# A twelve-layer decoder on eight cores: first loads split and reordered, context masks made later, new turns

## The chip, the cores and the metric

The kernel runs on all 8 cores of one Trainium2 chip. Each core has five engines that run at once and wait for each other by semaphores: TensorE (PE in the profile, with its weight loads as PEld), VectorE (DVE), ScalarE (ACT), GpSimd (POOL) and SyncE (SP), which here issues every transfer. The metric is the time in microseconds (us) of the slowest core, as a median of several runs. The core that is profiled is the slowest one of its execution.

## The reference

The input is x, 16 sequences of 256 tokens by 128 channels, with a context of 64 tokens for each. Twelve layers follow, in four rounds of self-attention, cross-attention to the context and a feed-forward block, each with a layer norm ahead of it and a residual sum behind:

```python
x = x + _L0_attn_ref(_layernorm(x, axis=-1), ...)            # L0a: causal, 4 segments of 64, 16 heads of 8
x = x + _L0_xattn_ref(_layernorm(x, axis=-1), ctx_1024, ...) # L0x: 256 queries, 64 context keys
x = x + _L0_ffn_ref(_layernorm(x, axis=-1), ...)             # L0f: 16 experts, each takes its best 32 tokens
x = x + _L1_attn_ref(...)                                    # L1a: one head, causal
x = x + _L1_xattn_ref(_layernorm(x, axis=-1), ctx_1024, mask_BxS2_bf0, ...)  # L1x: with a key mask
...                                                          # L1f quantized, L2a, L2x, L2f (8 experts), L3a
x = x + _L3_xattn_ref(...)                                   # L3x
x = x + _L3_ffn_ref(...)                                     # L3f: four low-rank experts, one chosen
```

Only L1x uses the mask of the context. Biases of several layers are kept as three bf16 parts, whose sum is added by a matmul.

## The kernel before, in words

Each core takes two sequences. They are the two streams, 0 and 1, with buffers and PSUM banks of their own, and both pass through the same twelve layers. For each engine there is one Python generator per stream that records that stream's instructions; every `yield` ends a turn. VectorE and GpSimd have a third generator, number 2, with the setup work. The order in which an engine executes is written out by hand: a string of digits for each engine in the table `ORDER` says whose turn comes next. An engine executes strictly in that order, so an instruction that waits holds up all that stands behind it on its engine, of the other stream too.

```python
            for n in ORDER[kind]:
                next(programs[int(n)], END)
```

SP issues all loads at the start, in the order of the program. The weights lie in one big buffer and are loaded by groups, each with a semaphore of its own. The first group, `base`, holds the identity (needed by the first transpose), the causal masks of L0a, and two tables for the routing of L0f (`count`, `spread`, `slot`). Then comes one load of all bias rows (1,024 columns), then the weights of L0a, the `heads` tables that spread queries and keys over the heads, x of stream 1 and the context of stream 0 (four small loads: `ctx`, `ctxT`, `mask_row_u8`, `mask_col_u8`).

The opening of a stream runs so: VectorE takes the statistics of x (lines 142 to 145), GpSimd the reciprocal root (173), VectorE the normalized x (159, `xn`), TensorE transposes it (240), ScalarE copies it out (254, `xnT`), TensorE projects queries and keys (337, 352). These are split into two f16 parts: ScalarE makes the high part (417, 425), VectorE the low part (444 of the queries, 453 of the keys, both into `scratch`). TensorE spreads them over the heads (361, 362), ScalarE copies these operands (429, 432), TensorE makes the values with their bias (205, 207), and then the first scores, four units of which VectorE takes the maxima (488 to 499, 621). From the maxima `nm` is made (626, 627), turned (506) and added to the queries (631). The second scores (521 to 530), their exponentials (580), the values (543) and the output (555, 645, 398, 404) end in the residual sum (649).

Setup on VectorE, the third generator: memsets, casts of identity, masks and `spread`, the split of the first 256 bias columns into three parts (2031 to 2034), later the scaling of weights of two layers, the split of the other 768 columns, and constants of L3f. GpSimd's third generator takes a root for L3f (1980) and quantizes the weights of L1f (1986 to 1990). The masks of the context are scaled to -1e30 at lines 1839 and 1840, right behind the first norm of a stream and in the same turn as what follows it.

## Time and profile before

| what | value |
| --- | --- |
| median of 3 runs | 417.28 us (417.13 to 417.40) |
| the profiled execution | 417.7 us |
| span of its slowest core (core 5) | 415.1 us |
| spans of the eight cores | 410.8 to 415.1 us |
| mean granted TensorE clock of the cores | 0.841 to 0.865 of full speed |
| PE busy | 333.1 us (80%) |
| DVE busy | 226.5 us (55%) |
| ACT busy | 188.2 us (45%) |
| POOL busy | 34.5 us (8%) |
| chain that ended last | PE 60%, DVE 21%, ACT 10%, issue 4% |
| loads | 18.14 MB, nearly all in the first seventh of the span |

The profiled execution's own time is 2.6 us longer than its span. TensorE is the busiest engine, but no single line holds more than 7% of the chain: the two streams alternate between engines, and what costs is the time in which both wait. In several slices of the page its granted clock is between 0.5 and 0.7 of full speed.

### The profile page before, as it was taken

To read this page: it belongs to the slowest core of one execution; us is meant where nothing else is said; L and a number is where in the kernel's file an instruction comes from. 1 tells how busy PE (TensorE), PEld (TensorE's weight loads), DVE (VectorE), ACT (ScalarE), POOL (GpSimd) and SP (SyncE) were. 2 spreads that over 40 slices of the span, in tenths; PEclk is the share of its full clock that TensorE was granted. 3 is DMA by queue.
4 is the path that set the end of the run, shared out by engine and by line. 5 is a ranking of instruction groups with operands and counts; after the bars stand their busy time and mean duration, and the time that the engine had idled before them with its cause. 6 is when DMAs were issued, how large, how long until landed. Compare 5 with 4: busy or idle time off the path is not lost.

```text
span 415.1 us, 6522 instructions; the slowest of 8 cores (410.8 to 415.1 us)
## 1 busy us (share of the span) xinstructions
PE 333.1 (80%) x2570; PEld 225.5 (54%) x2570; DVE 226.5 (55%) x642; ACT 188.2 (45%) x452; POOL 34.5 (8%) x54
## 2 busy tenths in 40 slices
PE   0798876989887779848778889999998498887865
PEld 0555443446374446415427679999996243554443
DVE  6563657456545484485796572432217980166453
ACT  1222233242443434489598368546453247543410
POOL 3004810000000010000100100000000000010020
PEclk9999995589997595956976999999999756897955
DMA  7999482000000000000000000000000000000000
GB/s 184 300 339 322 136 320 87 0 3 2 0 2 2 0 2 2 0 1 2 0 0 2 1 2 0 2 0 2 2 0 2 1 2 1 2 2 0 2 0 25
DMA packets 4077, 18.14 MB, mean 44 GB/s; under 512 B 1360, under 2 KB 2384, under 8 KB 3664
## 3 DMA queue, kind: packets, MB, share of 16 engines
q1 hardware_dynamic: 4048, 17.74, 13.5%
q8 instruction: 20, 0.33, 0.3%
q14 instruction: 9, 0.07, 0.1%
HBM read 17.47 MB, written 0.26 MB: 43 GB/s over the span
## 4 chain that ended last, share of the span: by engine, by line
PE 60%; DVE 21%; ACT 10%; issue 4%; DMA 1%; SPq 1%; POOL 1%; POOLq 0%; DVEq 0%; ACTq 0%
PE ps L1433 7%; PE ps L1446 7%; DVE negm L621 5%; PE ps L543 5%; PE ps L527 4%; ACT e L700 3%; PE ps L903 2%; PE ps L1264 2%; DVE negm L716 2%; PE ps L1255 2%; PE ps L1116 2%; PE ps L506 2%; DMA mask_col_u<-in_mask_col 1%; PE ps L555 1%; PE ps L493 1%
## 5 line engine op out<-in xcount | busy, mean ns | idle before, releaser
L173 POOL TENSOR_TENSOR rstd<-mv,neg_half 128x2 f32<-128x2 f32 x24 | 17.1, 713 | 351.7 <-DVE mv L145 316.9
L621 DVE TENSOR_REDUCE negm<-ps 128x8 f32<-128x512 f32 (+2 forms) x48 | 37.4, 815 | 7.6 <-PE ps L499 2.7
L1474 ACT ACTIVATE scratch<-ps,weights_sb 128x256 f32<-128x256 f32 x64 | 26.0, 477 | 21.6 <-PE ps L1446 21.4
L1433 PE MATMUL ps<-weights_sb,scratch 128*128 128x128 f32 x256 | 33.1, 278 | 0.0
L1433 PEld LDWEIGHTS ps<-weights_sb,scratch 128*128 128x128 f32 x256 | 32.0, 191 | 1.3 <-DVE x_sb L1510 0.5
L1446 PE MATMUL ps<-xnT,weights_sb 128*128 128x256 f32 x128 | 31.3, 384 | 0.0
L580 ACT ACTIVATE e<-ps 128x512 f32<-128x512 f32 (+1 forms) x40 | 19.6, 534 | 23.4 <-PE ps L527 12.9
L700 ACT ACTIVATE e<-ps,negm 128x256 f32<-128x256 f32 x64 | 29.4, 486 | 1.6 <-DVE negm L716 1.4
L527 PE MATMUL ps<-operands 32*64 32x256 f16 (+2 forms) x192 | 24.8, 348 | 5.3 <-DVE operands L631 2.6
L1510 DVE SCALAR_TENSOR_TENSOR x_sb<-ps,gate,x_sb 128x128 f32<-128x128 f32 x32 | 9.7, 345 | 30.4 <-PE ps L1435 30.4
L1446 PEld LDWEIGHTS ps<-xnT,weights_sb 128*128 128x128 f32 x128 | 22.9, 190 | 2.5
L493 PE MATMUL ps<-operands 32*128 32x64 f16 (+2 forms) x288 | 19.8, 231 | 4.8 <-DVE operands L449 2.6
L716 DVE TENSOR_REDUCE negm<-ps 128x4 f32<-128x1024 f32 x16 | 19.3, 1220 | 6.2 <-PE ps L681 6.1
L240 PE MATMUL ps<-weights_sb,xn 128*128 128x128 f32 x48 | 11.6, 328 | 11.3 <-DVE xn L159 10.3
L254 ACT ACTIVATE xnT<-ps 128x256 f32<-128x256 f32 x22 | 8.4, 384 | 26.9 <-PE ps L240 26.8
L159 DVE TENSOR_SCALAR xn<-x_sb,mv,rstd 128x128 f32<-128x128 f32 x48 | 14.5, 343 | 8.5 <-POOL rstd L173 8.4
L493 PEld LDWEIGHTS ps<-operands 32*128 32x128 f16 (+1 forms) x288 | 12.3, 103 | 11.7 <-issue 5.3
L527 PEld LDWEIGHTS ps<-operands 32*64 32x64 f16 (+1 forms) x192 | 8.4, 121 | 18.7 <-ACT e L580 7.0
L506 PE MATMUL ps<-ident_h,nm 128*128 128x128 f16 (+1 forms) x72 | 9.1, 303 | 8.6 <-DVE nm L627 8.6
L681 PE MATMUL ps<-operands 32*128 32x256 f16 x64 | 8.0, 354 | 9.5 <-ACT e L700 7.0
L240 PEld LDWEIGHTS ps<-weights_sb,xn 128*128 128x128 f32 x48 | 5.5, 158 | 15.6 <-DMA weights_sb<-in_weights 7.4
L700 ACT ACTIVATION_READ_ACCUMULATOR e<-ps,negm 128x1 f32 x64 | 14.0, 218 | 0.0
(342 smaller groups left out, 732.6 us busy)
## 6 DMA issues: line engine op xcount, KB each, us to landing
weights_sb<-in_weights SPq DMA_DIRECT2D x1, 6536.0 KB, 25.6
weights_sb<-in_weights SPq DMA_DIRECT2D x1, 4116.0 KB, 15.2
weights_sb<-in_weights SPq DMA_DIRECT2D x1, 1890.0 KB, 30.9
weights_sb<-in_weights SPq DMA_DIRECT2D x6, 257.5 KB, 7.6
weights_sb<-in_raw SPq DMA_DIRECT2D x1, 706.0 KB, 5.3
weights_sb<-in_raw SPq DMA_DIRECT2D x1, 512.0 KB, 7.4
heads<-in_heads SPq DMA_DIRECT2D x1, 512.0 KB, 9.3
weights_sb<-in_weights SPq DMA_DIRECT2D x1, 402.0 KB, 6.1
```

Source lines behind the costliest of these rows:

```text
L173: nc.gpsimd.tensor_tensor(S.rstd[:], S.mv[:, 0:TILES, 1], K.neg_half[:], ALU.pow).then_inc(S.G.sem, S.G.hit(L, "rstd"))
L493: ins = nc.tensor.matmul(out, S.qop[r, g * nq + t * P:][:, 0:mq], S.kop[r, g * nk:(g + 1) * nk], start=L != "L0a", stop=L not in ("L0a", " ...
L506: ins = nc.tensor.transpose(S.misc_h[:, g * nq + t * P:][:, 0:mq], S.nm[0:mq, t, g], K.ident_h[0:mq, 0:mq])
L527: ins = nc.tensor.matmul(out, S.kop[r, g * nk + k * P:][:, 0:mk], S.qop[r, g * nq:(g + 1) * nq], start=L != "L0a", stop=L != "L0a")
L543: ins = nc.tensor.matmul(out, values, S.probs((n * SLOTS + j) * kt + k)[:, i * nq:(i + 1) * nq], start=k == 0, stop=k == kt - 1)
L580: nc.scalar.activation(S.probs(u)[:, 0:cols], scores, ACT.Exp, bias=bias, scale=scale)\
L621: nc.vector.tensor_reduce(out, scores, X, ALU.max, negate=True).then_inc(V.sem, V.hit(L, "max", u))
L700: ins = nc.scalar.activation(S.e[:, bank, n * SEQ:(n + 1) * SEQ], S.bank(bank)[:, n * SEQ:(n + 1) * SEQ], ACT.Exp, bias=S.negm[:, t, g, j: ...
L716: nc.vector.tensor_reduce(out, scores, X, ALU.max, negate=True).then_inc(V.sem, V.hit(L, "max", u))
L1433: nc.tensor.matmul(out, S.scratch[:, (e % 2) * 1024 + c * SEQ + t * P:][:, 0:P], W(L, "w2")[:, (e * MOE_C + c) * P:][:, 0:P], start=c == 0 ...
L1446: ins = nc.tensor.matmul(S.bank(n % 3)[:, c * SEQ:(c + 1) * SEQ], W(L, "w1")[:, e * MOE_H + (2 * i + c) * P:][:, 0:P], S.xnT[:], start=Tru ...
L1474: ins = nc.scalar.activation(S.scratch[:, (e % 2) * 1024 + (2 * i + c) * SEQ:][:, 0:SEQ], S.bank(n % 3)[:, c * SEQ:(c + 1) * SEQ], ACT.Gel ...
```

## The change

Four things are edited. (1) `base` is cut into a small `base` (259 columns instead of 804) and a group `tables` (545 columns), which is loaded later, behind the context of stream 1. (2) The bias rows are loaded in two parts: the first 256 columns now behind `L0a` and `heads` instead of ahead of them, the other 768 behind `tables`; each split waits for its own load, and the cast of `spread` waits for `tables`. (3) The masks of the context are made in a turn of their own when a stream enters L0x, and TensorE, which until now relied on VectorE's wait, waits for the context itself. (4) All four strings of `ORDER` are new, from the first layer to the last; the casts of the setup are now two turns. TensorE waits for `sim2` at the start of L0f.

```diff
 GROUPS = {
-    "base": [("ident", 128), ("guard", 1), ("slot", 1), ("part", 2), ("mask_qk", 64), ("mask_kq", 64),
-             ("count", 32), ("spread", 512)],
+    "base": [("ident", 128), ("guard", 1), ("part", 2), ("mask_qk", 64), ("mask_kq", 64)],
+    "tables": [("slot", 1), ("count", 32), ("spread", 512)],
...
+    if L == "L0x":
+        pe.wait_ge(S.context_loaded, 16 * 4)
     pe.wait_ge(V.sem, V.at(before, "x"))
...
+    K.prepared(pe, "sim2")
     pe.wait_ge(A.sem, A.at(before, "xnT"))
...
     gpsimd=(
-        "01000111000222222222221112220001110000001111110000000111111100011100011100011100011100110011"
+        "01000111000222211122222222220001110001110001110000000111111100011100011100011100011100110011"
...
-                if kind == "vector":
-                    eng.wait_ge(context_loaded[n], 16 * 4)
-                    prepared(eng, "blank")
-                    nc.vector.tensor_scalar(S.mask_row[:], S.mask_row_u8[:], BIG, None, ALU.mult)
-                    link(nc.vector.tensor_scalar(S.mask_col[:], S.mask_col_u8[:], BIG, None, ALU.mult))
                 before = "start"
                 for L in LAYERS:
+                    if kind == "vector" and L == "L0x":
+                        eng.wait_ge(S.context_loaded, 16 * 4)
+                        prepared(eng, "blank")
+                        nc.vector.tensor_scalar(S.mask_row[:], S.mask_row_u8[:], BIG, None, ALU.mult)
+                        link(nc.vector.tensor_scalar(S.mask_col[:], S.mask_col_u8[:], BIG, None, ALU.mult))
+                        yield
...
                 load_weights("base")
-                sp.dma_start(stage[:, 0:RAW_ROWS], raw[:, 0:RAW_ROWS]).then_inc(rows_loaded, 16)
                 load_weights("L0a")
                 sp.dma_start(K.heads[:], heads).then_inc(heads_ready, 16)
+                sp.dma_start(stage[:, 0:FIRST_BIASES], raw[:, 0:FIRST_BIASES]).then_inc(rows_loaded, 16)
                 load_x(1)
                 load_context(0)
                 load_weights("L0x")
                 load_context(1)
+                load_weights("tables")
+                sp.dma_start(stage[:, FIRST_BIASES:RAW_ROWS], raw[:, FIRST_BIASES:RAW_ROWS]).then_inc(K.more_rows_loaded, 16)
...
-    nc.vector.tensor_copy(K.ident_bf[:], K.ident)
-    K.prepares("vector", nc.vector.tensor_copy(K.spread_bf[:], K.w("base", "spread")), "ident")
+    K.prepares("vector", nc.vector.tensor_copy(K.ident_bf[:], K.ident), "ident")
+    yield
     dve.wait_ge(rows_loaded, 16)
     split(0, 0, FIRST_BIASES)
     yield
+    K.loaded(dve, "tables")
+    nc.vector.tensor_copy(K.spread_bf[:], K.w("base", "spread"))
+    yield
     K.loaded(dve, "L3f")
...
+    dve.wait_ge(K.more_rows_loaded, 16)
     split(1, FIRST_BIASES, BIASES - FIRST_BIASES)
```

The lines of the changed kernel are 2 to 13 higher than those of before. How the new strings move the work is shown at three places. The names end in the stream's number.

The first is VectorE in the opening of L0a: the end of the first bias split, the statistics of stream 1, the masks, and the low parts of stream 0's queries and keys (444, 453), in the kernel before.

```order
L2034 SCALAR_TENSOR_TENSOR biases<-weights_sb 128x256
L142 BN_STATS stats_1<-x_sb 128x6 x2
L145 BN_AGGR mv_1<-stats_1 128x2 x2
L1839 TENSOR_SCALAR mask_row_0<-mask_row_u8_0 128x64
L1840 TENSOR_SCALAR mask_col_0<-mask_col_u8_0 128x1
L444 SCALAR_TENSOR_TENSOR scratch_0<-ps_0,weights_sb,scratch_0 128x64
L453 SCALAR_TENSOR_TENSOR scratch_0<-ps_0,weights_sb,scratch_0 128x64
L159 TENSOR_SCALAR xn_1<-x_sb,mv_1,rstd_1 128x128 x2
```

In the changed kernel the low part of stream 0's queries (448) comes right behind its normalized x.

```order
L161 TENSOR_SCALAR xn_0<-x_sb,mv_0,rstd_0 128x128 x2
L448 SCALAR_TENSOR_TENSOR scratch_0<-ps_0,weights_sb,scratch_0 128x64
L2069 CAST ident_h<-weights_sb 128x128
L2071 CAST mask_qk<-weights_sb 128x256
L2071 CAST mask_kq<-weights_sb 128x128
L2072 CAST ident_bf<-weights_sb 128x128
L457 SCALAR_TENSOR_TENSOR scratch_0<-ps_0,weights_sb,scratch_0 128x64
L2040 CAST weights_sb<-weights_sb 128x256
L2041 SCALAR_TENSOR_TENSOR weights_sb<-weights_sb 128x256
L2042 CAST weights_sb<-weights_sb 128x256
L2043 SCALAR_TENSOR_TENSOR biases<-weights_sb 128x256
L144 BN_STATS stats_1<-x_sb 128x6 x2
```

The masks are gone from here; the low parts stand ahead of the bias split, but the four casts of the setup now stand between them, behind the queries' low part instead of ahead of it.

The second place is VectorE in the later part of L0a: the split of the other 768 bias columns (2031 to 2034), the maxima of stream 1 (621) and the output of stream 0 (644, 645), before.

```order
L2031 CAST weights_sb<-weights_sb 128x768
L2032 SCALAR_TENSOR_TENSOR weights_sb<-weights_sb 128x768
L2033 CAST weights_sb<-weights_sb 128x768
L2034 SCALAR_TENSOR_TENSOR biases<-weights_sb 128x768
L215 COPY vstack_1<-ps_1 64x8x8 x2
L621 TENSOR_REDUCE negm_1<-ps_1 64x4
L644 RECIPROCAL rden_0<-ps_0 64x16
L645 TENSOR_TENSOR on_0<-ps_0,rden_0 64x128
```

And in the changed kernel:

```order
L625 TENSOR_REDUCE negm_1<-ps_1 64x4 x2
L2040 CAST weights_sb<-weights_sb 128x768
L2041 SCALAR_TENSOR_TENSOR weights_sb<-weights_sb 128x768
L2042 CAST weights_sb<-weights_sb 128x768
L2043 SCALAR_TENSOR_TENSOR biases<-weights_sb 128x768
L630 TENSOR_SCALAR nm_1<-negm_1 64x16
L631 SCALAR_TENSOR_TENSOR nm_1<-negm_1,nm_1 64x16
L648 RECIPROCAL rden_0<-ps_0 64x16
L649 TENSOR_TENSOR on_0<-ps_0,rden_0 64x128
```

The big split now stands behind all maxima of stream 1, and between them and `nm_1`, which is made of them; stream 0's output stands behind both, where before only one of the maxima stood between the split and it.

The third place is GpSimd at the passage from L0a to L0x: the root for L3f, the quantization of L1f's weights and the reciprocal root of stream 1's norm (173), before.

```order
L1980 TENSOR_TENSOR tmp<-tmp,half4 128x4
L1986 TENSOR_SCALAR weights_sb<-weights_sb 128x512
L1988 TENSOR_SCALAR weights_sb<-weights_sb 128x512
L1990 TENSOR_SCALAR w1q<-weights_sb 128x512
L1986 TENSOR_SCALAR weights_sb<-weights_sb 128x512
L1988 TENSOR_SCALAR weights_sb<-weights_sb 128x512
L1990 TENSOR_SCALAR w2q<-weights_sb 128x512
L1986 TENSOR_SCALAR weights_sb<-weights_sb 128x4
L1988 TENSOR_SCALAR weights_sb<-weights_sb 128x4
L1990 TENSOR_SCALAR b1q<-weights_sb 128x4
L1986 TENSOR_SCALAR weights_sb<-weights_sb 1x128
L173 TENSOR_TENSOR rstd_1<-mv_1,neg_half 128x2
```

In the changed kernel:

```order
L1989 TENSOR_TENSOR tmp<-tmp,half4 128x4
L1995 TENSOR_SCALAR weights_sb<-weights_sb 128x512
L1997 TENSOR_SCALAR weights_sb<-weights_sb 128x512
L1999 TENSOR_SCALAR w1q<-weights_sb 128x512
L175 TENSOR_TENSOR rstd_1<-mv_1,neg_half 128x2
L1995 TENSOR_SCALAR weights_sb<-weights_sb 128x512
```

Stream 1's reciprocal root was behind ten of the quantization's twelve instructions and is now behind three of them.

## Rows read from the trace of the kernel before

**Rows 1.** The chain of waits, opening; start us, length us, what.

```profile
7.01 6.04 DMA mask_col_u<-in_mask_col
```

**Rows 2.** SP's loads; start us, us, engine, line, operation, output, input.

```profile
2.08 0.43 SPq L1892 DMA_DIRECT2D weights_sb<-in_weights  x1
...
10.43 0.43 SPq L1911 DMA_DIRECT2D weights_sb<-in_raw  x1
```

**Rows 3.** The page's loads; line, count, KB, us to landing.

```profile
weights_sb<-in_weights SPq DMA_DIRECT2D x1, 402.0 KB, 6.1
...
weights_sb<-in_raw SPq DMA_DIRECT2D x1, 706.0 KB, 5.3
```

**Rows 4.** Timeline of VectorE, opening; start us, us, operation, [idle, releaser].

```profile
5.04 0.49 DVE L142 BATCH_NORM_STATS2 stats<-x_sb 128x6 f32<-128x128 f32 x2
...
7.27 0.23 DVE L2060 CAST ident_h<-weights_sb 128x128 f16<-128x128 f32 x1
...
9.08 0.29 DVE L2031 CAST weights_sb<-weights_sb 128x256 bf16<-128x256 f32 x1 [0.78 <-DMA weights_sb<-in_raw]
...
10.26 0.48 DVE L2034 SCALAR_TENSOR_TENSOR biases<-weights_sb 128x256 bf16<-128x256 bf16 x1
...
13.07 0.21 DVE L1839 TENSOR_SCALAR mask_row<-mask_row_u 128x64 bf16<-128x64 uint8 x1
...
13.38 0.28 DVE L444 SCALAR_TENSOR_TENSOR scratch<-ps,weights_sb,scratch 128x64 f16<-128x64 f32 x1
...
16.94 0.42 DVE L621 TENSOR_REDUCE negm<-ps 64x4 f32<-64x256 f32 x1 [0.57 <-PE ps L499]
...
17.85 0.42 DVE L621 TENSOR_REDUCE negm<-ps 64x4 f32<-64x256 f32 x1 [0.49 <-PE ps L499]
```

**Rows 5.** Timeline of TensorE and ScalarE, opening.

```profile
8.10 0.39 ACT L254 ACTIVATE xnT<-ps 128x256 f32<-128x256 f32 x1 [6.09 <-PE ps L240]
...
10.44 0.69 PE L337 MATMUL ps<-xnT,weights_sb 128*128 128x64 f32 x2 [2.38 <-DMA weights_sb<-in_weights]
...
11.17 0.31 ACT L417 ACTIVATE scratch<-ps,weights_sb 128x64 f16<-128x64 f32 x1 [2.69 <-PE ps L337]
...
15.32 0.48 PE L205 MATMUL ps<-weights_sb,xnT 128*64 128x64 f32 x4
```

**Rows 6.** Timeline of TensorE and VectorE, later part of L0a.

```profile
21.59 0.29 PE L521 MATMUL ps<-mask_kq,ident_bf 128*128 128x128 bf16 x1
...
22.09 0.54 DVE L2031 CAST weights_sb<-weights_sb 128x768 bf16<-128x768 f32 x1
...
24.32 1.02 DVE L2034 SCALAR_TENSOR_TENSOR biases<-weights_sb 128x768 bf16<-128x768 bf16 x1
...
31.55 0.28 DVE L649 TENSOR_TENSOR x_sb<-ps,x_sb 64x128 f32<-64x128 f32 x1 [0.49 <-PE ps L405]
...
33.72 0.29 PE L521 MATMUL ps<-mask_kq,ident_bf 128*128 128x128 bf16 x1
```

**Rows 7.** Timeline of GpSimd and VectorE, L0x.

```profile
38.64 1.94 POOL L1986 TENSOR_SCALAR weights_sb<-weights_sb 128x512 f32<-128x512 f32 x1
...
42.68 0.62 POOL L1990 TENSOR_SCALAR w1q<-weights_sb 128x512 bf16<-128x512 f32 x1
...
43.28 2.48 DVE L621 TENSOR_REDUCE negm<-ps 128x8 f32<-128x512 f32 x4 [0.76 <-PE ps L493]
...
51.71 0.67 DVE L159 TENSOR_SCALAR xn<-x_sb,mv,rstd 128x128 f32<-128x128 f32 x2 [0.20 <-POOL rstd L173]
```

**Rows 8.** Timeline of TensorE: first and last of nine groups of stream 1.

```profile
43.60 0.66 PE L543 MATMUL ps<-e,vstack 128*32 128x64 f32 x16
...
54.45 0.57 PE L240 MATMUL ps<-weights_sb,xn 128*128 128x128 f32 x2
```

**Rows 9.** Stretch: us, busy PE, PEld, DVE, ACT, POOL, clock, DMA; first gather.

```profile
60.00:70.00 10.00, 5.60 (x58) 3.24 (x54) 7.84 (x27) 3.12 (x7) 0.71 (x1) 0.58 0.51 163
...
77.30 3.78 PE L882 MATMUL ps<-e,xn 128*128 128x512 f32 x4
```

41 lines of the change are left out of this document (22 added, 19 removed).

## The prediction

> **What bounds the kernel now.** I read the page first (busy shares, granted clock by slice), then the chain of waits of the first 80 us, then the timelines of the opening, of the passage from L0a to L0x, and the busy time by stretch. The page shows TensorE busy for 80% of the span and no other engine for more than 55%, so what costs is the time in which both streams wait for something other than TensorE, and the stretches at the lower clock. The reader should see three things. First, the opening is bound by loads. Stream 0's transposed input is there at 8.10 + 0.39 = 8.49 us, but its projection starts at 10.44 and waited for a load [rows 5]. The low part of its queries starts at 13.38, right behind the masks (13.07) [rows 4], which waited for the last small load of the context, issued at 7.01 and landed 6.04 later [rows 1], although the high part had been ready at 11.17 + 0.31 = 11.48 [rows 5]. Second, from then on each engine is a queue: what a stream wins is passed on only if the other stream's instructions do not stand ahead of it. Third, around 60 to 70 us TensorE is busy for only 5.60 of 10 us and its granted clock is 0.58 of full speed, a mix of its two levels [rows 9]: stream 0 routes tokens there in a long row of small VectorE steps, and stream 1's cross-attention is all that fills TensorE.
>
> **The change part by part.** All sums are made against the profiled execution, 417.7 us (span 415.1), which is 0.4 above the median of 417.28.
>
> The loads. L0a's weights were the fourth load, issued at 2.08 [rows 2], with 128 (x) + 402 + 512 KB ahead of them. They now stand behind 128 + 130 KB, 515 KB with their own 257. In before, x and `base`, 530 KB together, had landed when the casts that need `base` began, at 7.27 [rows 4]; the page's 6.1 us for that load fits [rows 3]. So I take 7.3 for L0a's weights, which is ahead of 8.49: the projection starts at 8.5, 1.9 us earlier. `heads` then ends at 1,027 KB; the first 1,042 KB of before were there at 9.08 [rows 4], so it is not late either. `tables` takes the place in SP's queue where the 706 KB load stood, at 10.43 [rows 2], and the loads behind it are issued two issues of 0.43 us later. The 706 KB took 5.3 us [rows 3], which gives 15.7 as a late bound; the early bound is that it is never waited for.
>
> The Trainium skill speaks against splitting loads (DMA: Bandwidth & Descriptors, section Rules for kernel authors): many small transfers should be coalesced, as below some 64 KB mostly overhead is paid. The pieces here are 128 KB and more, and the rows price the split at two issues of 0.43 us in a queue that nobody waits for at that point. By the rule at its hardest the split alone would give back a part of the 1.9 us; by the rows nothing.
>
> The masks. Without their wait the queries' low part follows the high part. That one began 0.73 us behind the projection and took 0.31 [rows 5], so the low part starts at 8.5 + 0.73 + 0.31, about 9.6 instead of 13.38: 3.8 us earlier. The masks themselves, two small operations of 0.3 us together, now stand in the passage to L0x; stream 0's lie in the wait for GpSimd's root and cost nothing, stream 1's stand ahead of stream 0's maxima (0.3 us, counted below).
>
> What is late next. (a) The four casts ran from 7.27 on while VectorE had nothing else [rows 4]; now they wait behind the queries' low part and delay the keys' low part. Four of 0.23 make 0.9 us: keys' low part at 10.8, done at 11.1. (b) The first bias split, 9.08 to 10.26 + 0.48 = 1.66 us [rows 4], was long done when the values wanted it; now it starts at 11.1 and ends at 12.75, and the values with it: 12.8 instead of 15.32 [rows 5], 2.5 earlier. (c) The first maximum was taken at 16.94 [rows 4]. Now stream 1's whole norm stands ahead of it on VectorE; stream 0's took 5.04 to 7.27, 2.2 us with its pass through GpSimd [rows 4]; then the cast of `spread` and the copy of the values, half a us each. That makes 15.9, only 1.0 earlier, and if `tables` lands at its late bound 0.7 of it goes too. (d) The other three maxima stand behind both low parts of stream 1. From the normalized input at 15.0 the chain is 1.2 to the copied transpose, one unit of scores of stream 0 that TensorE has ahead (0.91, the distance of two maxima [rows 4]), 0.73 + 0.31, so 18.2; the two low parts and three maxima of 0.42 end near 20.1. In before they ended at about 20.2. Stream 0's gain of 3.8 us is gone there. (e) TensorE now has four first-score units of stream 1, 4 x 0.91 = 3.6 us, ahead of stream 0's second scores, which began at 21.59 [rows 6]: they slip by about 3. (f) The big split, 22.09 to 24.32 + 1.02 = 3.25 us [rows 6], used to run while stream 0's second scores were made; now it stands with `nm_1` ahead of stream 0's output. Together I take stream 0's residual sum at 31.9 instead of 31.55: no gain, 0.3 us of loss. Bounds for it: 1.0 earlier if the split's load and the maxima come as early as they can, 3.2 later if (e) passes on whole; 0.3 lies nearest to the rows. (g) Stream 1 is what wins: its maxima are done some 4 us earlier, and its second scores start near 30 instead of 33.72 [rows 6].
>
> L0a to L0x. GpSimd quantizes the first weight matrix from 38.64 to 42.68 + 0.62 = 43.30 [rows 7]. In before stream 1's input came so late that its reciprocal root found GpSimd free of it; now the statistics are ready near 41 and the root waits until 43.3, takes 0.7, and the normalized input comes at 44.1 instead of 51.71 [rows 7]. Behind it on VectorE wait the copy of stream 1's values, its masks and then stream 0's maxima of L0x: 44.1 + 0.67 + 0.46 + 0.3 = 45.5 instead of 43.28 [rows 7]. Stream 0 loses 2.2 us there, stream 1 is 7.6 ahead. What this is worth is TensorE's work moved forward: nine groups of stream 1, from the values of L0a at 43.60 to the transposes of L0x at 54.45 [rows 8], whose starts lie 4.3 us of TensorE time before the next group's, are now done ahead of stream 0's maxima. 4.3 - 2.2 = 2.1 us of gain, if from there on TensorE sets the pace.
>
> The later turns. L0f to L3f have new strings too. The tail of the program (L3f) has the same order on VectorE and TensorE as before, and in between the two streams stand about as far apart as they did. No row of before shows a new order. One turn in the wrong place cost 0.7 us, 3.25 us or 4.7 us in the places above, one in the right place as much, so I bound this part by 4 us to either side and take nothing. TensorE's waits for `sim2` and for the context find both long done: nothing; if a load were that late, a us.
>
> Sum: 417.7 - 2.1 = 415.6, or against the median 417.28 - 2.1 = 415.2 us.
>
> **The rivals.** Slower: the filler is used up. In before stream 1's cross-attention ran beside stream 0's routing and kept TensorE busy for 5.60 of 10 us [rows 9]. If stream 1 is 7.6 us ahead, that work is done before the routing starts, and stream 0, 2.2 us late at its maxima, reaches the first gather of L0f, at 77.30 in before [rows 9], some 2.5 us later, with nothing gained for it. From there TensorE has little slack to win it back. That gives 417.3 + 2.5 = 419.8. For it speaks that (a) to (f) all end with stream 0 late; against it, that stream 1's routing can also start earlier. It decides if the first gather starts later than 79.
>
> Faster by more: the two streams, now closer together, close the hole at 60 to 70 us. At full clock 5.60 us of TensorE work at 0.58 would take 5.6 x 0.58 = 3.2, 2.4 us less, and the next stretch has about the same at stake: 2.1 + 2 x 2.4 gives 410.4. For it: TensorE's clock falls only after the hole. Against it: the routing is VectorE's row of small steps, which stays. The Trainium skill's rule on the clock (TensorE: Matmul & The Clock Gate, section HAM oscillation) is that gaps in TensorE's work bring its clock down and the work behind them then runs at the lower rate. This trace agrees at 60 to 70 us.
>
> No change: what stream 1 gains is eaten by the waits (c), (f) and the one for GpSimd, and both kernels reach L1a together: 417.3.
>
> **How the numbers follow.** Forecast 0.36, faster by more 0.24, no change 0.14, slower 0.26. A difference of 0.2%, 0.8 us, is about what a measurement of this kernel can tell from none. The forecast's own range, with 4 us for the later turns to the one side and less to the other, is 411.5 to 417.5. Faster by over 0.2%: nearly all of the forecast and of the second rival, 0.60; slower 0.26; within 0.2% 0.14. The range for 8 in 10 reaches from 409 (the second rival with a part of the bound of the later turns) to 421 (the slower case with its 1 us of scatter).
>
> **What would show it.** Right: projection near 8.5, low part near 9.6, first maximum near 16, stream 0's residual sum near 32 with stream 1's second scores near 30, GpSimd's reciprocal root of stream 1 directly behind the third quantizing step, stream 0's first L0x maximum near 45.5, and the first gather of L0f within a us of 77. Wrong: L0a's weights landing after 8.5 (then the loads are not served in order of bytes), the cast of `spread` waiting for its load, a first gather after 79, or a gain or loss of more than 2 us that arises only behind L0f, which would be the new turns and not the loads.

## The result, and the profile after

The changed kernel takes 424.35 us (423.70 to 424.89) against 417.20 us of the kernel before on the same chip: a ratio of 1.0171, with an interval of 1.0151 to 1.0191. It is 7.15 us slower, where 2.1 us of gain were forecast, and outside the range. The profiled execution took 423.7 us, its slowest core 421.1 (core 7); before it was 417.7 and 415.1 (core 5). The difference to be found in the traces is thus 6.0 us of span.

The opening went nearly as worked out. Timeline of the kernel after; start us, us, engine, line, operation, [idle, releaser]; line numbers are some 4 higher than before:

```profile
8.62 0.66 PE L341 MATMUL ps<-xnT,weights_sb 128*128 128x64 f32 x2 [0.56 <-ACT xnT L258]
...
9.67 0.28 DVE L448 SCALAR_TENSOR_TENSOR scratch<-ps,weights_sb,scratch 128x64 f16<-128x64 f32 x1 [2.42 <-ACT scratch L421]
...
12.48 0.49 PE L209 MATMUL ps<-weights_sb,xnT 128*64 128x64 f32 x4 [1.05 <-DVE biases L2043]
...
15.17 0.42 DVE L625 TENSOR_REDUCE negm<-ps 64x4 f32<-64x256 f32 x1
...
29.94 0.29 PE L525 MATMUL ps<-mask_kq,ident_bf 128*128 128x128 bf16 x1
...
43.01 0.62 POOL L1999 TENSOR_SCALAR w1q<-weights_sb 128x512 bf16<-128x512 f32 x1
43.71 0.72 POOL L175 TENSOR_TENSOR rstd<-mv,neg_half 128x2 f32<-128x2 f32 x1
...
44.46 1.00 DVE L161 TENSOR_SCALAR xn<-x_sb,mv,rstd 128x128 f32<-128x128 f32 x2 [0.92 <-POOL rstd L175]
...
46.53 2.49 DVE L625 TENSOR_REDUCE negm<-ps 128x8 f32<-128x512 f32 x4
```

The projection starts at 8.62 instead of 10.44 [rows 5] and no longer waits for a load. The low part of the queries starts at 9.67 instead of 13.38 [rows 4]. GpSimd takes stream 1's root at 43.71, right behind the third quantizing step, and stream 1's normalized input comes at 44.46 instead of 51.71 [rows 7].

Then the hole of [rows 9] moves. Busy time by stretch of after (columns as in [rows 9]):

```profile
60.00:70.00 10.00, 8.25 (x52) 4.64 (x44) 3.57 (x13) 3.58 (x8) 0.72 (x1) 1.00 0.52 165
70.00:80.00 10.00, 4.07 (x20) 2.37 (x20) 7.84 (x31) 1.12 (x4) 0.69 (x1) 1.00 0.00 0
```

And the first gather of L0f, timeline of TensorE in after:

```profile
81.53 1.20 PE L887 MATMUL ps<-e,xn 128*128 128x512 f32 x1
```

The stretch from 60 to 70 us is now filled (8.25 us of TensorE at full clock instead of 5.60 at 0.58), but TensorE is busy for only 4.07 us of the next ten, and the first gather comes 4.2 us later than in [rows 9]. The next ten us are so empty on all eight cores (3.9 to 5.4 us busy); the rest depends on the core: the clock stands at 1.00 from 60 to 80 us on three of the eight and at 0.64 to 0.72 on the others (before: 0.52 to 0.63), and the first gather comes at 77.4 to 81.5 us, before at 76.6 to 78.9.

Where the end is lost is read from the residual sums on VectorE. First the kernel before (core 5): the sums of L0f of both streams, the last of L2f, and then those of L3a, L3x and L3f, stream 0 and stream 1 each:

```profile
100.35 0.42 DVE L1073 TENSOR_TENSOR x_sb<-ps,x_sb 128x256 f32<-128x256 f32 x1 [1.03 <-PE ps L945]
122.91 0.42 DVE L1073 TENSOR_TENSOR x_sb<-ps,x_sb 128x256 f32<-128x256 f32 x1 [1.09 <-PE ps L945]
...
314.99 0.61 DVE L1510 SCALAR_TENSOR_TENSOR x_sb<-ps,gate,x_sb 128x128 f32<-128x128 f32 x2 [1.05 <-PE ps L1435]
362.88 0.42 DVE L649 TENSOR_TENSOR x_sb<-ps,x_sb 128x256 f32<-128x256 f32 x1 [2.20 <-PE ps L405]
370.01 0.42 DVE L649 TENSOR_TENSOR x_sb<-ps,x_sb 128x256 f32<-128x256 f32 x1
388.39 0.42 DVE L649 TENSOR_TENSOR x_sb<-ps,x_sb 128x256 f32<-128x256 f32 x1 [2.14 <-PE ps L405]
393.69 0.41 DVE L649 TENSOR_TENSOR x_sb<-ps,x_sb 128x256 f32<-128x256 f32 x1
408.34 0.41 DVE L1073 TENSOR_TENSOR x_sb<-ps,x_sb 128x256 f32<-128x256 f32 x1
412.55 0.42 DVE L1073 TENSOR_TENSOR x_sb<-ps,x_sb 128x256 f32<-128x256 f32 x1 [3.79 <-PE ps L1563]
```

The same of the kernel after (core 7):

```profile
105.64 0.42 DVE L1078 TENSOR_TENSOR x_sb<-ps,x_sb 128x256 f32<-128x256 f32 x1 [1.91 <-PE ps L950]
121.13 0.42 DVE L1078 TENSOR_TENSOR x_sb<-ps,x_sb 128x256 f32<-128x256 f32 x1 [3.10 <-PE ps L950]
...
311.29 0.61 DVE L1515 SCALAR_TENSOR_TENSOR x_sb<-ps,gate,x_sb 128x128 f32<-128x128 f32 x2 [1.05 <-PE ps L1440]
361.92 0.42 DVE L653 TENSOR_TENSOR x_sb<-ps,x_sb 128x256 f32<-128x256 f32 x1 [2.54 <-PE ps L409]
370.34 0.42 DVE L653 TENSOR_TENSOR x_sb<-ps,x_sb 128x256 f32<-128x256 f32 x1
390.55 0.42 DVE L653 TENSOR_TENSOR x_sb<-ps,x_sb 128x256 f32<-128x256 f32 x1 [3.03 <-PE ps L409]
398.31 0.42 DVE L653 TENSOR_TENSOR x_sb<-ps,x_sb 128x256 f32<-128x256 f32 x1 [0.56 <-PE ps L409]
414.56 0.42 DVE L1078 TENSOR_TENSOR x_sb<-ps,x_sb 128x256 f32<-128x256 f32 x1 [0.56 <-PE ps L1568]
418.52 0.42 DVE L1078 TENSOR_TENSOR x_sb<-ps,x_sb 128x256 f32<-128x256 f32 x1 [3.54 <-PE ps L1568]
```

At the last sum of L2f the changed kernel is 314.99 - 311.29 = 3.7 us ahead. From there to the last sum it takes 107.2 us instead of 97.6, 9.7 more; 9.7 - 3.7 = 6.0, the whole difference between these two executions. Over all eight cores the last sum of L2f lies at 309.0 to 312.0 us in after and at 310.8 to 315.0 in before. The 9.7 consist of 2.7 up to L3a of stream 0, 1.3 between the streams of L3a, 1.8 and 2.5 in the two of L3x, 1.6 up to L3f of stream 0, less 0.25 at the end.

What that time consists of stands on the page: the busy time of TensorE and its granted clock, first of before, then of after.

```profile
PE 333.1 (80%) x2570; PEld 225.5 (54%) x2570; DVE 226.5 (55%) x642; ACT 188.2 (45%) x452; POOL 34.5 (8%) x54
...
PEclk9999995589997595956976999999999756897955
```

```profile
PE 343.9 (82%) x2570; PEld 229.1 (54%) x2570; DVE 227.9 (54%) x642; ACT 185.0 (44%) x450; POOL 34.2 (8%) x54
...
PEclk9999999989997779977589999999997556875555
```

The same 2,570 matmul records keep TensorE busy for 10.8 us more, while VectorE's time grows by 1.4 and ScalarE's falls. No work was added to TensorE; it did part of it at the lower of its two levels (1.2 instead of 2.4 GHz). The stretch from the last sum of L2f to the last sum of all, first of before, then of after, shows how much of the loss this is:

```profile
315.00:413.00 98.00, 74.53 (x626) 42.73 (x624) 56.06 (x150) 37.67 (x72) 4.90 (x7) 0.76 0.01 2
```

```profile
311.30:419.00 107.70, 87.23 (x626) 48.67 (x623) 56.42 (x150) 37.91 (x72) 4.90 (x7) 0.62 0.01 2
```

The same 626 matmuls take 12.7 us more there, at a mean clock of 0.62 instead of 0.76, while the time in which TensorE is idle falls from 23.5 to 20.5 us. So the stretch is not longer for longer waits. The clock row agrees: the last four digits, some 42 us, are 5. In before only the last two are.

### The profile page after: what moved, and what is told of

It reads as the page before. It is cut to its first block, busy times and chain, and to the rows that moved or that the text cites. A ratio compares the mean times of both kernels' runs of the same rounds, so it can differ in the third digit from the quotient of the medians.

```text
span 421.1 us, 6521 instructions; the slowest of 8 cores (416.0 to 421.1 us)
## 1 busy us (share of the span) xinstructions
PE 343.9 (82%) x2570; PEld 229.1 (54%) x2570; DVE 227.9 (54%) x642; ACT 185.0 (44%) x450; POOL 34.2 (8%) x54
## 4 chain that ended last, share of the span: by engine, by line
PE 60%; DVE 21%; ACT 12%; issue 4%; POOL 2%; POOLq 0%; DVEq 0%; ACTq 0%
PE ps L1438 7%; PE ps L1451 7%; PE ps L547 5%; DVE negm L625 4%; ACT e L704 3%; PE ps L531 3%; PE ps L908 2%; PE ps L408 2%; PE ps L497 2%; PE ps L559 2%; ACT e L584 2%; PE ps L341 2%; PE ps L1240 1%; PE ps L510 1%; PE ps L1269 1%
## 5 line engine op out<-in xcount | busy, mean ns | idle before, releaser
L497 PE MATMUL ps<-operands 32*128 32x64 f16 (+2 forms) x288 | 22.5, 253 | 4.7 <-DVE operands L453 2.3
L244 PE MATMUL ps<-weights_sb,xn 128*128 128x128 f32 x48 | 12.8, 359 | 13.2 <-DVE xn L161 12.6
L497 PEld LDWEIGHTS ps<-operands 32*128 32x128 f16 (+1 forms) x288 | 13.8, 112 | 14.7 <-issue 6.7
L531 PEld LDWEIGHTS ps<-operands 32*64 32x64 f16 (+1 forms) x192 | 8.9, 124 | 18.4 <-ACT e L584 5.3
L244 PEld LDWEIGHTS ps<-weights_sb,xn 128*128 128x128 f32 x48 | 6.3, 173 | 18.4 <-issue 9.6
L547 PE MATMUL ps<-e,vstack 128*32 128x256 f32 (+1 forms) x128 | 12.9, 554 | 1.6 <-ACT e L584 1.6
```

The lines of the kernel that those rows point to most:

```text
L244: ins = nc.tensor.transpose(S.bank(2)[:, t * P:(t + 1) * P], S.xn[:, t], K.ident)
L497: ins = nc.tensor.matmul(out, S.qop[r, g * nq + t * P:][:, 0:mq], S.kop[r, g * nk:(g + 1) * nk], start=L != "L0a", stop=L not in ("L0a", " ...
L531: ins = nc.tensor.matmul(out, S.kop[r, g * nk + k * P:][:, 0:mk], S.qop[r, g * nq:(g + 1) * nq], start=L != "L0a", stop=L != "L0a")
L547: ins = nc.tensor.matmul(out, values, S.probs((n * SLOTS + j) * kt + k)[:, i * nq:(i + 1) * nq], start=k == 0, stop=k == kt - 1)
```

## The experiments

Two measures serve throughout: the median with its ratio to the kernel before (95% interval), and, for each of the eight cores, the tail, that is the time from the last residual sum of L2f to the last one of L3f. In before the tail is 97.4 to 97.6 us on all eight cores, in after 104.1 to 104.2 on seven and 107.2 on core 7. All hybrids carry the changed kernel's code unless told otherwise, and only `ORDER` is put together from pieces of both, cut where the two strings have reached the same point of the program. Such a cut puts turns side by side that stand so in neither kernel, and can make a wait that neither has.

| kernel | median | ratio | first sum of L3a in the tail | tail of the cores | PE busy |
| --- | --- | --- | --- | --- | --- |
| before | 417.2 | 1 | 47.8 to 47.9 | 97.4 to 97.6 | 333.1 |
| after | 424.35 | 1.0171 | 49.9 to 50.6 | 104.1 to 107.2 | 343.9 |
| e1 after, old turns behind L2f | 419.94 | 1.0061 | 47.6 to 49.7 | 97.3 to 103.4 | 336.6 |
| e2 before, new turns behind L2f | 424.01 | 1.0158 | 50.0 to 50.3 | 101.5 to 105.0 | 338.4 |
| e3 after, all turns old | 415.88 | 0.9971 | 47.7 to 48.0 | 97.4 to 97.7 | 333.2 |
| e4 after, old turns from L1a on | 425.32 | 1.0193 | 47.6 to 47.9 | 97.4 to 101.5 | 337.6 |
| e5 e3, new turns in L3a alone | 423.01 | 1.0141 | 49.9 to 50.1 | 98.9 to 105.2 | 341.5 |
| e6 e3, new turns in L3x, L3f alone | 416.42 | 0.9983 | 47.7 to 47.9 | 97.8 to 98.0 | 333.4 |

### The loads, the opening, the tail (e1 to e4)

e1 takes after and lays the turns behind L2f as before had them; e2 is the mirror of it, before's own code with the new turns behind L2f. What differs is seen best on VectorE in e2, at the passage from L2f to L3a:

```diff
 L1510 SCALAR_TENSOR_TENSOR x_sb<-ps_1,gate_1,x_sb 128x128 x2
-L142 BN_STATS stats_1<-x_sb 128x6 x2
-L145 BN_AGGR mv_1<-stats_1 128x2 x2
 L458 CAST operands_0<-ps_0 128x1024
+L142 BN_STATS stats_1<-x_sb 128x6 x2
+L145 BN_AGGR mv_1<-stats_1 128x2 x2
 L159 TENSOR_SCALAR xn_1<-x_sb,mv_1,rstd_1 128x128 x2
...
```

e1, expected: 

> The changed kernel with the turns of the kernel before from the end of L2f on (L3a, L3x, L3f); everything ahead of that, the loads and the masks are as changed. In the trace the changed kernel is 3.7 us ahead at the last residual sum of L2f and loses 9.7 us behind it. Theory (the new turns of L3a to L3f cost it, TensorE runs at its lower clock there): the loss goes and the lead stays, 424.35 - 9.7 = 414.6, between 413 and 417. Rival (the streams come into L3a in another phase, and the loss would come with any order): 423 to 425. Rival (the loads, the masks): 424.

Measured: 419.94 us, 1.0061 [1.0046, 1.0076]. It gives back 4.4 of the 7.15 us, less than expected. Cores 1, 2 and 5 have the tail of before (97.3 to 97.6), three others 101.5, two 103.4, though all eight run the same instructions from sums of L2f that lie within 1.6 us.

e2, expected: 

> The kernel before with the changed turns from the end of L2f on and nothing else changed (loads, masks and all turns ahead of it are those of before). Theory (the new turns of L3a to L3f cost it): 417.2 + 9.7 = 427, at least 423, TensorE at its lower clock over most of L3x and L3f. Rival (another phase of the streams on the way into L3a): 417 to 418. Rival (loads, masks): 417.

Measured: 424.01 us, 1.0158 [1.0130, 1.0186]. The new turns behind L2f cost 6.8 us without any of the other edits.

e3 has the new loads, groups, waits and masks with before's four strings, in which only the added turns are put in; TensorE's first line of the table, as a sign of it:

```diff
 ORDER = dict(
     tensor=(
-        "0000000011101000110111111000000000101110110110100010010011010111110000010100011110000110101110111101"
+        "0100000100100010001001000010101111000110011000000110101001000101001101000101011101010111011101101101"
...
```

e3, expected: 

> The loads and the masks as changed, all turns those of the kernel before; where the change has more turns, they stand as near as can be to where the work stood (casts and first split together, the masks directly ahead of a stream's first turn of L0x, the cast of spread behind stream 1's normalized input). Theory: neutral, 416 to 418, the opening a little earlier (projection near 8.6, the low part of the queries still behind the first split). Rival (the loads or masks cost by themselves): 422 to 425.

Measured: 415.88 us, 0.9971 [0.9947, 0.9995]. The loads and masks by themselves gain 1.2 us (0.2 to 2.2 by the interval), and its tails are those of before.

e4 keeps the new strings up to the end of L0f of stream 0 and has the old ones from there on; on TensorE, stream 1's L0f is still under way at the cut. The line of TensorE's string in which it lies:

```diff
-        "1000110100011011000100100001010110011011011111000101010000001000001001010001111100010101111010011111"
+        "1000110100011011000100100001010110011011001110001100000010101000000000010001011011111010011110111001"
```

e4, expected: 

> Loads, masks and turns as changed up to the end of L0f, and the turns of the kernel before from L1a on. Theory (only the end costs): 414 to 418, since the opening and L0a to L0f are about neutral in the trace (stream 0 is 5.3 us late at the end of L0f, stream 1 is 1.8 early) and L1a to L3f are those of before. Rival (the streams come out of L0f in another phase, and every order behind it then loses): 422 to 425.

Measured: 425.32 us, 1.0193 [1.0166, 1.0220], not the 414 to 418 expected. The tails are good (seven cores at 97.4 to 97.6). But the last sums of L2f come at 315.5 to 321.4 instead of 308.6 to 313.1 in e3, about 7 us later. Some 5 us of that arise right behind the cut. TensorE in before, and then in e4 (core 2), where stream 0's L1a meets stream 1's L0f:

```profile
114.36 0.66 PE L771 MATMUL ps<-weights_sb,scratch 128*128 128x128 f32 x4 [0.19 <-ACT scratch L793]
```

```profile
118.52 1.12 PE L775 MATMUL ps<-weights_sb,scratch 128*128 128x128 f32 x4 [3.89 <-ACT scratch L797]
119.57 3.44 PE L930 MATMUL ps<-weights_sb,e 128*32 128x128 f32 x64
```

Right behind the cut TensorE waits 3.9 us for ScalarE, on all eight cores; before waits 0.19 there, and after takes stream 1's 64 matmuls (line 930) first. Behind the wait these take 3.4 to 3.7 us instead of 2.04. Stream 0 has its sum of L0f at 102.4 to 106.1, as in after (before: 99.5 to 101.2), but stream 1 has its own at 125.8 to 129.2, where after has it at 117.9 to 121.6 (before: 122.1 to 123.8). So e4 does not price the new opening.

What is shown of the turns ahead of L2f is their sum. The last sums of L2f lie at 309.0 to 312.0 in after and at 308.6 to 313.1 in e3, which has none of the new turns; in e2, which is before's own program up to there, they lie at 307.2 to 312.2. To within this spread the new turns ahead of L2f neither gain nor lose, and the lead of 3.7 us in the two executions above is not shown to come from the change.

In medians all turns together cost 424.35 - 415.88 = 8.5. Those behind L2f cost 424.35 - 419.94 = 4.4 by e1 and 6.8 by e2; e1's figure is the smaller one because five of its cores keep a long tail with the old turns too. e4 stands 9.4 above e3 and 5.4 above e1, but both figures contain its wait.

### Which turns of the tail (e5, e6)

Both start from e3. e5 has the new turns in L3a alone, e6 in L3x and L3f alone. e6's edit on VectorE and ScalarE:

```diff
-L625 TENSOR_REDUCE negm_0<-ps_0 128x8 x3
+L625 TENSOR_REDUCE negm_0<-ps_0 128x8 x2
 L219 COPY vstack_1<-ps_1 64x8x8 x2
-L625 TENSOR_REDUCE negm_0<-ps_0 128x8
+L625 TENSOR_REDUCE negm_0<-ps_0 128x8 x2
...
 L1583 ACTIVATE top4_0<-top4_0 128x8
-L1579 ACTIVATE scratch_1<-ps_1,weights_sb 32x256
+L1583 ACTIVATE top4_1<-top4_1 128x8
 L1586 ACTIVATE scratch_0<-ps_0 15x256
-L1583 ACTIVATE top4_1<-top4_1 128x8
```

e5, expected: 

> The loads and masks as changed, the turns of the kernel before (as in the third experiment, 415.88 us), only L3a has the changed turns. From the last residual sum of L2f to the end the old turns take 97.3 to 97.6 us on every core of before, the changed ones 104.2 (107.2 on one core); of the 7 us some 3.7 arise up to stream 1's residual sum of L3a (47.6 + 7.1 against 49.9 + 8.7). Theory (TensorE's clock falls earlier in L3a with the changed turns): 3.5 to 7 us over the old turns, 419 to 423, since a lower clock can be carried on into L3x. Rival (the loss is made by the turns of L3x and L3f themselves): 416.

Measured: 423.01 us, 1.0141 [1.0121, 1.0162]; 7.1 us more than e3, of the 8.5 that all turns together cost.

e6, expected: 

> The loads and masks as changed, the turns of before, only L3x and L3f have the changed turns. Theory (the loss arises in L3a and is carried on by the clock): 416 to 418. Rival (the turns of L3x and L3f make it): 419 to 423, with 18.4 us from stream 1's sum of L3a to stream 0's of L3x grown to about 20.

Measured: 416.42 us, 0.9983 [0.9974, 0.9993]; 0.5 us more than e3 in the median, with intervals that overlap, and 0.4 us more in the tail of every core. It comes from a turn on ScalarE in L3f, which the prediction did not look at. Timeline of TensorE in e6:

```profile
404.55 0.80 PE L1567 MATMUL ps<-weights_sb,xnT 128*128 128x128 f32 x2 [2.30 <-ACT scratch L1586]
```

Stream 0's `scratch` now stands behind stream 1's `top4` on ScalarE, and TensorE waits 2.30 us for it. Part of that wait only replaces one between the two streams, and the net price is 0.4 us in the tail.

What e5 loses in L3a is seen on core 0 of both runs, in the row of value matmuls on TensorE that stands ahead of L3a's first sum. Timeline of e3:

```profile
350.19 0.65 PE L547 MATMUL ps<-e,vaug 128*32 128x256 f32 x2
...
350.62 0.56 PE L547 MATMUL ps<-e,vaug 128*32 128x256 f32 x2
...
351.23 0.41 PE L547 MATMUL ps<-e,vaug 128*32 128x256 f32 x2
```

The same of e5:

```profile
353.99 0.65 PE L547 MATMUL ps<-e,vaug 128*32 128x256 f32 x2
...
354.41 0.54 PE L547 MATMUL ps<-e,vaug 128*32 128x256 f32 x2
...
354.78 0.39 PE L547 MATMUL ps<-e,vaug 128*32 128x256 f32 x2
```

Up to 350.6 us in e3 and up to 354.4 in e5 each group of these takes 0.65 us, then 0.39 to 0.41. Counted from each run's own last sum of L2f (310.76 and 311.10 us) the clock comes back 3.5 us later, and work that falls into that time takes about twice as long: half of 3.5 is 1.7, of the 2.1 us by which L3a's first sum moves in the tail (50.1 instead of 47.9). On this core little more is lost: L3x's first sum follows faster than in e3 and the tail is 98.9. The cores that set e5's time lose the rest in the stages behind, up to a tail of 105.2.

### Is it the clock? (e7, e8)

If the lower clock is the loss, work that nobody reads, put on TensorE where it waits, must make the kernel faster. e7 is e3 with such matmuls, e8 is after with the same. They read the `heads` tables and write to banks that are overwritten or not read before; nothing is left out.

```diff
+def fill(nc, K, out, n):
+    for _ in range(n):
+        nc.tensor.matmul(out[:, 0:SEQ], K.heads[:, 2, 0], K.heads[:, 0, 0:2].rearrange("p g k -> p (g k)"), start=True, stop=True)
...
+    if L == "L3x" and S.n == 1:
+        fill(nc, K, S.bank(1), 4)
...
+    if S.n == 1:
+        fill(nc, K, S.bank(1), 12)
```

By the page there are 51 of them (2,621 matmul records instead of 2,570), ahead of waits of L3x and L3f.

e7, expected: 

> The third experiment's kernel (415.88 us) with 47 matmuls of 256 columns more whose result nobody reads, put where TensorE waits in L3x and L3f (3 to 12 at a place, 0.11 us each at full clock, 0.21 at half). They add 5 us of TensorE work at full clock, nearly all of it in waits. Theory (the clock falls in these waits and costs what follows): the granted clock stays at full for most of the last 20 us, where it is 0.50 now, and the tail behind L2f takes 94 to 96 us instead of 97.5: 412 to 415. Rival (the waits set the pace, the clock does not): the same time or up to 3 us more, 416 to 419.

Measured: 414.02 us, 0.9924 [0.9908, 0.9939], 1.9 us less than e3 and 3.1 less than before on the same chip (417.11). The tail is 95.5 to 95.6 on all cores. Busy time by stretch at the end (columns as in [rows 9]), first e3, then e7:

```profile
396.00:408.00 12.00, 8.17 (x27) 5.34 (x26) 6.87 (x44) 1.63 (x5) 0.69 (x1) 0.50 0.02 6
```

```profile
396.00:408.00 12.00, 10.12 (x62) 6.70 (x60) 7.00 (x44) 1.63 (x5) 0.70 (x1) 0.92 0.04 12
```

With TensorE busy for 10.12 instead of 8.17 us the clock stays at 0.92 instead of 0.50. What that does to the work that counts is seen in L3f: the pair of matmuls of line 1567 in e3, then the same (line 1585 there) in e7:

```profile
407.69 0.80 PE L1567 MATMUL ps<-weights_sb,xnT 128*128 128x128 f32 x2 [0.46 <-ACT scratch L1586]
```

```profile
406.82 0.49 PE L1585 MATMUL ps<-weights_sb,xnT 128*128 128x128 f32 x2
```

0.80 becomes 0.49 us. Between the last sum of L3x and the last of L3f the time shrinks from 18.9 to 16.9 us.

e8, expected: 

> The changed kernel (424.35 us) with the same 47 unread matmuls in the waits of L3x and L3f; its order is untouched. Theory (its last 45 us run at the lower clock): the granted clock comes back in L3x or L3f and 3 to 6 us with it, 418 to 421. Rival (the order itself costs the 7 us, whatever the clock): 424 to 427.

Measured: 420.20 us, 1.0073 [1.0053, 1.0092]: 4.15 of the 7.15 us come back without moving a turn. Stream 0's sum of L3f follows L3x's last after 14.0 instead of 15.3 to 16.2 us, and stream 1's follows that after 4.6 to 5.0 instead of 4.0, probably the price of the added matmuls; the first sum of L3a, which lies ahead of all the added matmuls, stays at 49.9 to 50.6.

After itself at the end of its core 7 (compare the stretch of e3 above):

```profile
384.00:396.00 12.00, 10.47 (x69) 5.64 (x62) 4.03 (x12) 4.23 (x9) 0.70 (x1) 0.50 0.00 1
396.00:408.00 12.00, 9.14 (x34) 6.59 (x32) 6.10 (x33) 1.65 (x5) 1.42 (x2) 0.50 0.00 0
```

In before the first of these stretches stood at 0.92:

```profile
384.00:396.00 12.00, 9.67 (x78) 5.94 (x75) 5.74 (x20) 4.39 (x10) 1.46 (x3) 0.92 0.01 1
```

There the cross-attention of L3x runs. Its sixteen value matmuls take 1.07 us in e3 and 1.94 in after:

```profile
386.54 1.07 PE L547 MATMUL ps<-e,vstack 128*32 128x256 f32 x16
```

```profile
390.45 1.94 PE L547 MATMUL ps<-e,vstack 128*32 128x256 f32 x16
```

### Where in L3a (e9, e12, e13, e16, e17)

L3a's new turns fall into three parts. The first, around the projections (e16), and the second, at the maxima (e17), on VectorE:

```diff
 (e16)
-L144 BN_STATS stats_1<-x_sb 128x6 x2
-L147 BN_AGGR mv_1<-stats_1 128x2 x2
 L462 CAST operands_0<-ps_0 128x1024
+L144 BN_STATS stats_1<-x_sb 128x6 x2
+L147 BN_AGGR mv_1<-stats_1 128x2 x2
...
-L625 TENSOR_REDUCE negm_0<-ps_0 128x2x2
 L457 SCALAR_TENSOR_TENSOR scratch_1<-ps_1,weights_sb,scratch_1 128x256
-L625 TENSOR_REDUCE negm_0<-ps_0 128x2x2
+L625 TENSOR_REDUCE negm_0<-ps_0 128x2x2 x2
 (e17)
-L625 TENSOR_REDUCE negm_0<-ps_0 128x2x2
+L625 TENSOR_REDUCE negm_0<-ps_0 128x2x2 x3
 L462 CAST operands_1<-ps_1 128x1024
-L625 TENSOR_REDUCE negm_0<-ps_0 128x2x2
-L609 COPY vaug_1<-ps_1 128x32x8
-L625 TENSOR_REDUCE negm_0<-ps_0 128x2x2
-L625 TENSOR_REDUCE negm_1<-ps_1 128x2x2
 L625 TENSOR_REDUCE negm_0<-ps_0 128x2x2 x2
...
+L609 COPY vaug_1<-ps_1 128x32x8
```

The third (e13) is the order in which TensorE alternates between the second scores of the two streams:

```diff
-L531 MATMUL ps_1<-operands_1 128x256 x4
-L531 MATMUL ps_0<-operands_0 128x256 x2
-L531 MATMUL ps_1<-operands_1 128x256 x4
-L531 MATMUL ps_0<-operands_0 128x256 x2
-L531 MATMUL ps_1<-operands_1 128x256 x2
+L531 MATMUL ps_1<-operands_1 128x256 x6
+L531 MATMUL ps_0<-operands_0 128x256 x4
```

e9 is e5 with stream 0's operand addition one maximum earlier:

```diff
-L625 TENSOR_REDUCE negm_1<-ps_1 128x2x2 x2
+L625 TENSOR_REDUCE negm_1<-ps_1 128x2x2
 L635 TENSOR_TENSOR operands_0<-ps_0,operands_0 128x1024
```

e9, expected: 

> The fifth experiment's kernel (old turns but for L3a, 423.0 us) with one move in L3a: VectorE adds the turned maxima to stream 0's queries behind one maximum of stream 1, as in the old turns, and not behind two; TensorE turns nm_0 ahead of the unit of stream 1 that waits for vaug_1. In the traces that addition began 1.1 us later with the new turns. Theory (that late start is a direct part of the 2 us that L3a takes longer, the clock is the rest): stream 0's residual sum of L3a 48.9 us behind the last one of L2f instead of 50.0, and 420 to 423, since the clock in L3x still differs from core to core. Rival (the addition decides alone): 47.9 and 416 to 417. Rival (it doesn't matter): 50.0 and 423.

Measured: 419.25 us, 1.0048 [1.0022, 1.0074]. The first sum of L3a stays at 49.9 to 50.0 on all cores, so that addition is not what holds L3a. The median fell by 3.8 us all the same. In the profiled executions seven cores have a tail of 102.1 or less, in e5 four, and the longest is 105.3 in one and 105.2 in the other; what shortened the slowest core stays open.

e12 is e5 without the third part, e13 is e3 with the third part alone.

e12, expected: 

> The fifth experiment's kernel (old turns but for L3a, 423.0 us), in which TensorE's turns from nm_1 to the values of stream 1 are the old ones again: the second scores of the two streams alternate by one or two units, as ScalarE takes them, and not by three and four. VectorE and ScalarE have one and the same order there in both. Theory (with runs of three units TensorE waits for ScalarE between them, five gaps of 0.20 to 0.89 us; behind these gaps the clock comes back some 4 us later, and the values run at half pace for longer): stream 0's residual sum of L3a 47.5 to 48.5 us behind the last one of L2f instead of 50.0, total 416 to 420. Rival (the order of the maxima, the first part of L3a, costs the 2 us): 50.0 and 420 to 423.

Measured: 422.32 us, 1.0122 [1.0080, 1.0165], first sum of L3a at 50.1.

e13, expected: 

> The third experiment's kernel (all turns old, 415.9 us) with that one stretch of TensorE's turns in L3a as changed: three and four units of stream 1's second scores in a row. Theory: stream 0's sum of L3a 49.5 to 50 us behind the last one of L2f instead of 47.9, 419 to 423. Rival (the first part of L3a): 47.9 and 416.

Measured: 415.78 us, 0.9970 [0.9951, 0.9989], like e3. The theory of the second scores fell: they cost nothing.

e16 and e17 are e3 with the first and the second part alone.

e16, expected: 

> The third experiment's kernel (all turns old, 415.9 us), only the first third of L3a as changed: on VectorE the cast of stream 0's operands ahead of stream 1's statistics and the two low parts of stream 1 one behind the other, on TensorE one unit of first scores earlier. Theory (the order of the maxima costs the 2 us of L3a, not this): stream 0's residual sum of L3a 47.9 us behind the last one of L2f, 416. Rival (these turns): 50, 419 to 423.

Measured: 420.75 us, 1.0095 [1.0077, 1.0113]. First sum of L3a at 48.2 on three cores and 49.8 to 50.1 on five; tails 101.9 to 105.5.

e17, expected: 

> The third experiment's kernel, only the second third of L3a as changed: on VectorE four of stream 0's maxima in a row ahead of the cast of stream 1's operands, and none of stream 1's ahead of nm_0; on TensorE stream 1's first scores two and two between stream 0's second scores. Theory: 49.9 to 50.1 us instead of 47.9 to stream 0's sum of L3a, then by the clock 416 on the best and 421 to 423 on the slowest core. Rival (the first third): 47.9 and 416. Rival (it takes both thirds): 48 to 49 and 416 to 418.

Measured: 420.29 us, 1.0087 [1.0071, 1.0103]. First sum at 48.4 on one core and 49.9 to 50.0 on seven; tails 98.0 and 102.0 to 105.2. Each part alone loses 4 to 5 us against e3, both together (e12) 6.4, all three (e5) 7.1. They do not add up; each stage takes one of a few times (see below).

### Mending it (e10, e11, e14, e15, e18)

e10 adds to e7 thirteen such matmuls in L3a, where TensorE waits 3.4 us for `nm` of stream 0:

```diff
+    if L == "L3a" and S.n == 0:
+        pe.wait_ge(S.other.V.sem, S.other.V.at(L, "max", 0))
+        fill(nc, K, S.other.bank(0), 13)
```

e10, expected: 

> The seventh experiment's kernel (old turns, unread matmuls in the waits of L3x and L3f, 414.0 us) with 13 unread matmuls more, in L3a where TensorE waits 3.4 us for stream 0's nm at the lower clock. Theory (TensorE's clock comes back when it has been busy for a while, and L3a is bound by TensorE at the lower clock): the clock comes back some 3 us earlier, stream 0's sum of L3a 46 to 47 us behind the last one of L2f instead of 47.9, 412 to 413.5. Rival (L3a's pace is set by the exponentials on ScalarE): 414.

Measured: 413.82 us, 0.9922 [0.9907, 0.9938], the lowest median of all, but within its uncertainty that of e7. The tail is 95.2 to 95.7, the first sum of L3a at 47.6 to 47.9: filling that wait did not bring the clock back earlier for the values. On core 0 the clock stood at 1.00 from 20 to 22 us behind the last sum of L2f, where the seven others stood at 0.50, and fell again; that core has the 47.6.

e11 is e1 with the 51 matmuls of e7, two of the calls:

```diff
+        fill(nc, K, S.misc, 3)
...
+        fill(nc, K, S.bank(1), 10)
...
```

e11, expected: 

> The first experiment's kernel (the changed kernel with the old turns behind L2f, 419.9 us; its cores took 97.3 us behind L2f on three cores and 101.5 or 103.5 on five, by the clock in L3a and L3x) with the 47 unread matmuls of the seventh experiment in the waits of L3x and L3f. Theory (the difference between its cores is the clock, which can fall or stay up in L3x): every core takes 94 to 100 us behind L2f, 414 to 417. Rival (something else in the way into L3a): 419 to 421.

Measured: 418.57 us, 1.0021 [0.9993, 1.0049], not 414 to 417. Three cores have a tail of 96.7 to 96.8, five 102.2 to 102.4. What the five lose, they lose mostly ahead of the added matmuls, in L3a (sums at 49.6 and 58.4 instead of 47.5 and 54.7).

e14 is after with the third part of L3a undone, e15 the same with the 51 matmuls, e18 after with the second part undone.

e14, expected: 

> The changed kernel (424.35 us) with nothing undone but that one stretch of TensorE's turns in L3a. Theory (the stretch starts the loss, and L3x and L3f pass it on by the clock, not on every core): L3a 48 to 49.9 instead of 49.9 on each core, 418 to 422. Rival (the first part of L3a): 424.

Measured: 422.79 us, 1.0138 [1.0103, 1.0173]; tails 102.4 to 105.6.

e15, expected: 

> The same with the 47 unread matmuls in the waits of L3x and L3f. Theory: 414 to 418, below the 420.2 of the changed kernel with the matmuls alone. Rival: 420.

Measured: 419.37 us, 1.0056 [1.0037, 1.0075]; 3.4 us from the matmuls, somewhat less than the 4.15 that e8 showed on after.

e18, expected: 

> The changed kernel (424.35 us) with that second third of L3a, and nothing else, as before. Theory: 47.5 us to stream 0's sum of L3a on some cores and 49.6 on others, as in the first experiment, and from there by the clock: 417 to 421. Rival (the first third, or both): 423 to 425.

Measured: 421.26 us, 1.0115 [1.0090, 1.0141]. First sum of L3a at 48.2 to 48.3 on three cores, which have tails of 98.3 to 98.4, and at 49.8 on five, with tails of 102.3 to 104.0. Undoing one part brings the tail of before nearly back on some cores, but not on the slowest ones.

### One program, several tails

The eight cores run the same instructions, and still their tails differ in e1. Granted clock (the third number from the end) of the same stretch, L3a's values, first core 1 (tail 97.3), then core 3 (tail 103.4):

```profile
348.00:354.00 6.00, 5.40 (x71) 3.29 (x64) 0.19 (x1) 3.09 (x5) 0.00 (x0) 0.91 0.02 4
```

```profile
348.00:354.00 6.00, 6.00 (x63) 3.00 (x66) 0.00 (x0) 1.96 (x4) 0.00 (x0) 0.57 0.00 1
```

On core 1 the clock is back early in this stretch, on core 3 only at its end. e16 shows the same inside L3a. Here is the stretch from 40 to 43 us behind the core's own last sum of L2f, first core 0 (first sum of L3a at 48.2), then core 1 (49.8):

```profile
352.68:355.68 3.00, 3.00 (x52) 1.81 (x44) 0.00 (x0) 1.36 (x3) 0.00 (x0) 0.97 0.00 0
```

```profile
353.63:356.63 3.00, 3.00 (x36) 1.45 (x32) 0.00 (x0) 1.08 (x2) 0.00 (x0) 0.50 0.00 0
```

TensorE is busy throughout on both, with 52 matmuls on the one and 36 on the other. The order of turns is the same, and up to there the clock and the busy time of both cores run alike from the last sum of L2f on, so the 1.7 us between the two sums are the clock's. The new turns' own price in L3a is read where the clock comes back about as early as in e3: 48.2 - 47.9 = 0.3 us in e16, 48.4 - 47.9 = 0.5 on the one such core of e17.

The steps of the tail come from a short list in the runs without added matmuls: 7.1 or 8.4 to 8.8 us between L3a's two sums, mostly 17.3, 18.4, 19.1, 19.6 or 20.2 to L3x's first, 5.3, 5.8 to 6.0 or 7.8 to 7.9 to its second. Most of them recur from core to core to 0.1 us. The Trainium skill (TensorE: Matmul & The Clock Gate, section What's actually happening) says that the window over which the chip watches TensorE runs freely and does not reset with the kernel, so that the point of change moves from run to run. Steps that differ between cores with one program agree with that; no run here shows such a window.

## Why the prediction was wrong

**The loads and the opening: right in place and nearly in size.** Projection 8.5 forecast, 8.62 measured; low part 9.6 and 9.67; values 12.8 and 12.48; first maximum 15.9 and 15.17; stream 0's residual sum 31.9 and 32.02; stream 1's second scores near 30 and at 29.94; GpSimd's root 43.3 and 43.71; stream 1's input 44.1 and 44.46. The first maximum of L0x came at 46.53, 1.0 later than the 45.5 worked out: the normalizing took 1.00 instead of 0.67 us, and the masks beside the other work more than the 0.3 taken. Splitting the loads cost nothing that shows: L0a's weights had landed when the projection wanted them, and e3 as a whole gained 1.2 us.

**"4.3 - 2.2 = 2.1 us of gain, if from there on TensorE sets the pace": the condition did not hold.** The work of stream 1 that was moved forward was missing 30 us later: the hole went from 60 to 70 us into 70 to 80. The first gather came at 81.53, past the 79 from which the rival "the filler is used up" was to decide (on five of the eight cores it did), and by L0f stream 0 was 105.64 - 100.35 = 5.3 us late, while stream 1 was 1.8 early. That rival named this mechanism, but it is not what made the result: at the last sum of L2f after stands where e3 stands without any new turn, so the gain of 2.1 is not there, and a loss of 2.5 is not there either, to within the spread of the cores.

**"The later turns ... I bound this part by 4 us to either side and take nothing": the step that failed.** e3 keeps every edit but the turns and stands at 415.88, so the turns together cost 8.5 us where the prediction put nothing. The loss lies in the tail (6.8 in e2, 7.1 in e5 against e3; in after the tail is 6.6 us longer than before's on seven cores and 9.7 on the slowest). The prediction's own sign for this, a loss of more than 2 us that arises only behind L0f, came true. The bound was taken from single turns that hold up the work behind them, 0.7 to 4.7 us. The loss has another nature: it starts in L3a by some 2 us, and on the slowest cores the stages behind add to it, because TensorE does its work there at the lower level. Nor had the prediction compared ScalarE in L3f ("the same order on VectorE and TensorE as before" left it out); that cost 0.4.

**The clock was named only as a gain.** The second rival held that closing a hole brings the clock back, and that happened on three cores (1.00 from 60 to 80 us). The mean from 100 to 311 us is 0.89 to 0.90 on all cores, before 0.86 to 0.90. No gain of time at L2f came of it. That the same could be lost in the tail, where before's own clock row already stood at 5 in the last two slices, was not weighed. e7 and e8 show by themselves, with no turn moved, that the clock is worth 1.9 and 4.15 us there.

**What is shown and what stays open.** Shown: the loss lies behind L2f; L3a's new turns alone bring it about, with either of their first two parts; L3x's and L3f's hardly any; the time is TensorE's own work at the lower level (12.7 us more for the same 626 matmuls, with less idle time); within one order of turns a later return of the clock moves L3a's sum by 1.7 us (e16); and unread work that raises the clock gives back more than half of the loss. Not settled: which gap in the projections or the maxima moves the moment at which the clock returns in L3a. Filling the one long wait there (e10) did next to nothing, and moving one addition (e9) neither. Nor is it known why the old turns of L3a, which in before and in e3, e6, e7, e10 and e13 give the early sum and the short tail on all 48 cores, lose the tail on five of eight cores behind after's own L2f (e1: on two in L3a, on three only in L3x) and on one in e4. How the new turns up to L0f and those of L1a to L2f share their sum of nothing is open too, since e4 has a wait of its own.

## What to carry to other kernels

Where TensorE is the bound, read a new order's stages by the granted clock and by TensorE's busy time for the same count of instructions before looking for a longer wait: here 12.7 us more for 626 matmuls stood against 9.7 us of lost time. Test turns stage by stage, but look at the cut of each hybrid for a wait that neither kernel has (e4: 3.9 us). Compare all cores of both executions before calling one ahead, since the slowest cores of two can lie 3.7 us apart where another execution of before's turns (e2) shows no such lead. Of this change only the loads and masks were worth keeping (e3), and with 51 unread matmuls in the waits of L3x and L3f (e7) they beat both kernels, by 3.1 and 10.3 us. On several cores the slowest decides, so an order that is good on three cores of eight (e1, e11) is not good.

## What the runs showed of the hardware

One program on eight cores takes a stage in one of a few times: in e5 the step to L3x's first sum is 17.3, 18.4, 19.1, 19.6 or 20.2 us. In e16 the core whose clock was back (0.97, from 40 to 43 us behind the last sum of L2f) had L3a's first sum 1.7 us earlier than one that stood at 0.50 there. Adding 51 matmuls whose results nobody reads made a kernel 1.9 us faster, and a pair of 128x128 f32 matmuls went from 0.80 to 0.49 us by it. L3a's new turns (e5), a few places of one layer, shifted the return of TensorE's clock by 3.5 us and L3a's first sum by 2.1.
